# Output-weight products on VectorE, the last product by tiles, and a new order of the steps

## The edit

The products of the output weights are made by VectorE: TensorE spreads the two attention vectors over all partitions (`spread` 5), ScalarE copies them to a free tile (`arows5`), and `dots5` multiplies and sums them with the raw weight rows, four instructions for each of four blocks. The last product and the addition are made by tiles, tile 0 in bank B and tile 1 in bank A, and each tile is stored on its own. Four waits and a counter that other waits imply are left out. The scheduler's model has new durations and arrival times and extra delays for some pairs of steps (`LINK`); its tables of fitted numbers start again from zero, and the fillers are placed anew.

```diff
-         [("cols1", 0)] + [("wa", H1 + n) for n in range(H1)] + [("cols5", 0)] + ...
+         [("cols1", 0)] + [("dots5", c) for c in range(H1)] + [("cols5", 0)] + ...
-         [("whi", 0)] + [x for h in range(H1) for x in (("wcopy", H1 + h), ("split5", h))] +
+         [("whi", 0)] + [("arows5", 0)] + [("split5", h) for h in range(H1)] +
-         [("wturn", 0)] + [x for n in range(H1, 2 * H1) for x in (("wt", n), ("wdot", n))] +
+         [("wturn", 0), ("spread", 5)] +
...
-URGENT = {"x2": (56548431, 44888896, 4661205, 32280149),
+URGENT = {"x2": (6262246, -908393, 5089567, 512078), "x1": (4925958, -3111572, -4647253, 1360410),
...
+LINK = {("score", "smax"): 174, ("leak", "logit"): 100, ("smax", "spturn"): 92, ("spturn", "sprob"): 86,
...
 def delay(step, then):
-    return times(step)[1] + HOP.get(STEPS[step[0]][0] + STEPS[then[0]][0], 0)
+    return times(step)[1] + HOP.get(STEPS[step[0]][0] + STEPS[then[0]][0], 0) + LINK.get((step[0], then[0]), 0)
...
-WARM = {(SETUP, "aturn", 0): 11, (SETUP, "spread", 0): 3, (SETUP, "aturn", 2): 7, (0, "turn", 0): 9,
-        (0, "proj", 0): 11, (SETUP, "wdot", 3): 2, (1, "proj", 1): 3, (3, "mix", 0): 4, (0, "msg", 0): 17,
-        (1, "score", 2): 6, (3, "nbr", 0): 7, (1, "spturn", 3): 9, (2, "spturn", 3): 6, (0, "spturn", 0): 1,
-        (0, "spturn", 2): 3, (0, "spturn", 4): 2, (3, "score", 6): 3, (3, "score", 7): 7, (0, "oturn", 0): 6}
+WARM = {(SETUP, "spread", 0): 1, (SETUP, "aturn", 2): 6, (0, "turn", 0): 3, (0, "proj", 0): 15, (2, "dst", 0): 3,
+        (1, "mix", 0): 6, (3, "mix", 3): 6, (3, "eturn", 4): 15, (0, "turn", 4): 4, (3, "up", 0): 4,
+        (2, "msg", 0): 2, (2, "q", 0): 7, (0, "spturn", 1): 5, (3, "turn", 4): 2, (2, "score", 1): 2,
+        (0, "spturn", 3): 4, (2, "spturn", 0): 1, (3, "spturn", 2): 4, (2, "spturn", 5): 1, (1, "spturn", 7): 2}
...
+                def arows5(*_):
+                    act.wait_ge(set_pe, nth("spread", 5))
+                    act.activation(aOb[:, :, :], two(SET_BANK["spread", 5]), ACT.Copy).then_inc(set_act, 1)
...
+                def dots5(_, c):
+                    if c == 0:
+                        dve.wait_ge(w_in["W5"], w_counts["W5"])
+                        dve.wait_ge(set_act, nth("arows5"))
+                        dve.wait_ge(set_pe, nth("wdot", H1 - 1))
+                    dots([(WA5[:, t, j:j + 1], raw5[:, t, :], aOb[:, j, :]) for t in range(K * c, K * c + K) for j in range(2)])
+                    dve.sem_inc(set_dve, 1)
...
-                def store(s, _):
-                    sp.wait_ge(done[s], 1)
-                    sp.dma_start(rows(out, s), XO[s]).then_inc(stored, 16)
+                def store(s, t):
+                    sp.wait_ge(done[s], t + 1)
+                    sp.dma_start(rows(out, s)[:, t, :], XO[s][:, t, :]).then_inc(stored, 16)
...
-                def finish(s, _):
-                    dve.wait_ge(xb_up[s], 3)
-                    dve.wait_ge(product[s], WO)
-                    dve.tensor_tensor(XO[s], two(bankB[s]), XB[s][:, :, :], ALU.add).then_inc(done[s], 1)
+                def finish(s, t):
+                    if t == 0:
+                        dve.wait_ge(xb_up[s], 3)
+                    dve.wait_ge(product[s], WO + t)
+                    dve.tensor_tensor(XO[s][:, t, :], AB[s][1 - t][:, 0:D], XB[s][:, t, :], ALU.add).then_inc(done[s], 1)
...
                 def smax(s, h):
                     dve.wait_ge(score_up[s], h + 1)
-                    if h >= 2:
-                        dve.wait_ge(prob_up[s], GATS + h - 1)
-                    dve.sem_inc(reducing, 1)
...
                 def score(s, h):
...
-                    else:
-                        pe.wait_ge(smax_up[s], h)
+                    elif h == 1:
+                        pe.wait_ge(smax_up[s], 1)
...
-                def wo(s, _):
-                    pe.wait_ge(o_up[s], 1)
-                    pe.wait_ge(set_act, nth("whi", 7))
-                    for t in range(T):
-                        for k in range(K):
-                            last = pe.matmul(bankB[s][:, t * D:(t + 1) * D], OT[s][:, k, t * P:(t + 1) * P], woT[:, k, :],
-                                             start=(k == 0), stop=(k == K - 1))
+                def wo(s, t):
+                    if t == 0:
+                        pe.wait_ge(o_up[s], 1)
+                        pe.wait_ge(set_act, nth("whi", 7))
+                    for k in range(K):
+                        last = pe.matmul(AB[s][1 - t][:, 0:D], OT[s][:, k, t * P:(t + 1) * P], woT[:, k, :],
+                                         start=(k == 0), stop=(k == K - 1))
                     last.then_inc(product[s], 1)
```

More of the change, by code:

```diff
@@ L79 @@
     "D": [("dots0", 0), ("lo0", 0), ("adjf", 0), ("mask", 0), ("deg", 0)] + [("wa", n) for n in range(H1)] +
-         [("cols1", 0)] + [("wa", H1 + n) for n in range(H1)] + [("cols5", 0)] + [("wlo", 2), ("wlo", 3), ("wlo", 4), ("wlo", 5), ("wlo", 6), ("bob", 0), ("bias", 0)],
+         [("cols1", 0)] + [("dots5", c) for c in range(H1)] + [("cols5", 0)] + [("wlo", 2), ("wlo", 3), ("wlo", 4), ("wlo", 5), ("wlo", 6), ("bob", 0), ("bias", 0)],
     "A": [("acols", 0), ("split0", 0), ("acols", 2)] + [x for h in range(H1) for x in (("wcopy", h), ("split1", h))] +
-         [("whi", 0)] + [x for h in range(H1) for x in (("wcopy", H1 + h), ("split5", h))] +
+         [("whi", 0)] + [("arows5", 0)] + [("split5", h) for h in range(H1)] +
          [("whi", n) for n in range(2, 8)] + [("acols", 1), ("gbet", 0)],
     "P": [("aturn", 0), ("spread", 0), ("aturn", 2)] + [x for n in range(H1) for x in (("wt", n), ("wdot", n))] +
-         [("wturn", 0)] + [x for n in range(H1, 2 * H1) for x in (("wt", n), ("wdot", n))] +
+         [("wturn", 0), ("spread", 5)] +
          [("wturn", n) for n in range(2, 8)] + [("aturn", 1), ("bvo", 0), ("brows", 0), ("brows", 1)],
@@ L88 @@
 }
-SET_TIMES = {"adjf": 335, "dots0": 1640, "lo0": 675, "mask": 480, "deg": 1260, "wlo": 650, "lo1": 1280, "wa": 110, "cols1": 300,
-             "bias": 900, "cols5": 324, "wt": 480, "wdot": 480, "wcopy": 478, "bob": 335, "split0": 520, "whi": 478, "split1": 520,
+SET_TIMES = {"adjf": 335, "dots0": 1640, "lo0": 675, "mask": 480, "deg": 1260, "wlo": 650, "lo1": 1280, "wa": 110, "dots5": 1600, "arows5": 478, "cols1": 300,
+             "bias": 900, "cols5": 324, "wt": 480, "wdot": 880, "wcopy": 478, "bob": 335, "split0": 520, "whi": 478, "split1": 520,
              "split5": 520, "wturn": 480, "bvo": 1590, "lo5": 1225, "acols": 75, "gbet": 478,
@@ L93 @@
 STEPS.update({name: (e, SET_TIMES[name], SET_TIMES[name] + 110) for e in SET_STEPS for name, _ in SET_STEPS[e]})
[L95 to L99, removed]
+ARRIVE = {"adjf": 8500, "split0": 5150, "dots0": 5150, "split5": 16800, "dots5": 16800, "bvo": 22100}
+ARRIVE_W1 = (11060, 11700, 12700, 13350)
+ARRIVE_TURN = {0: 8500, 2: 16900, 3: 18600, 4: 19300, 5: 20700, 6: 20700, 7: 21400}
+ARRIVE_ROWS = (3800, 22100, 6500)
+ARRIVE_X = (3650, 6950, 10300, 22900)
 COPY_ON_D = {(s, h) for s in range(SLOTS) for h in range(H3) if h % 2}
@@ L110 @@
 BESIDE = 0
-TOGETHER = 90973670
+TOGETHER = 15951677
 LOUD = ("elo", "gb", "gain", "lo1", "lo5")
-SHARED = {"logit": 0.45, "pnorm": 0.45, "elast": 0.5, "elu": 0.15}
-FAVOUR = (-38344133, -11992659, -5876647, -5195524)
+SHARED = {"logit": 0.45, "pnorm": 0.45, "elast": 0.5, "elu": 0.15, "dots5": 0.6}
+FAVOUR = (1887789, -2792128, 1418581, 15851177)
 NONE = (0,) * SLOTS
-URGENT = {"x2": (56548431, 44888896, 4661205, 32280149),
[L119 to L183, removed]
+URGENT = {"x2": (6262246, -908393, 5089567, 512078), "x1": (4925958, -3111572, -4647253, 1360410),
+          "v": (4627172, 2028686, 3898899, 407428), "oT": (3629269, 574125, -176261, -3025185),
+          "spturn": (3256364, 1118123, -3745023, -3842543),
[3 rows of a table added]
+          "pvals": (2246024, 1990214, -3002522, 1713332), "leak": (2175600, -19544, 7928859, 3770753),
+          "done": (2119906, 3966678, 127777, -2391460), "mlo": (1612146, 7836368, 4779617, 7498983),
+          "pturn": (1477700, 79059, 1486818, 3404836), "ysum": (1370970, 5701249, -493377, 1001939),
+          "coefd": (1315358, 7398738, -1583791, -334330),
+          "norm": (1282890, 2543560, -3310597, -1901979), "onorm": (1273831, 348826, 1075531, 3752551),
+          "put": (946964, -2285114, 2613933, 469673), "elo": (937601, 1085519, -2908450, -1072338),
+          "vals": (805689, -6161171, 679953, 4157754), "sdp": (551770, 3697841, -1655336, -4147833),
+          "dst": (296377, 1497403, -1732717, 3477470), "spvals": (151904, -646922, 3017441, -1704086),
+          "msg": (57610, -2476356, 4436311, 1149784), "turn": (17884, 7513371, 1052345, 2541301),
+          "klo": (-74115, 2145252, -1013310, -2216303), "elu": (-243679, 1386089, -2778163, 694653),
+          "proj": (-430176, 1582251, -7161117, 184845),
+          "pnorm": (-531928, -2093682, 2373751, -3270621), "x0": (-608681, -4312438, 763133, 3804505),
```

(100 more changed lines are left out.)

## The computation

```python
h = relu(ln(x));  x = x + gat(h, W0, a_src, a_dst)          # one head, leaky slope 0.2
h = relu(ln(x));  e = [elu(gat_n(h, W_heads[n], a_heads[n])) for n in range(4)]   # slope 0.01
                  o = elu(gat(concat(e), W_out, a_out))
                  x = x + ln(relu(o @ w1 + b1) @ w2 + b2 + o) * gamma + beta
h = relu(ln(x));  x = x + deg * (h @ Wi.T + b) + adj @ (h @ Wj.T)
h = relu(ln(x));  x = x + attention(h, 8 heads, mask adj) @ Wo.T + bo

def gat(h, W, a):
    Wh = h @ W
    e = leaky(Wh @ a[:O] + (Wh @ a[O:]).T)        # = h @ (W @ a[:O]) + ...
    return softmax(where(adj, e, -inf)) @ Wh
```

## Where the time went without the edit

| | before |
|---|---|
| median of 3 runs | 276.27 us (275.70 to 277.18) |
| profiled execution, its own time | 276.73 us |
| profiled execution, span of its slowest core | 274.9 us |
| spans of all cores | 271.8 to 274.9 us |
| TensorE matmul busy | 255.4 us (93%) |
| VectorE busy | 199.4 us (73%) |
| ScalarE busy | 182.4 us (66%) |
| GpSimd busy | 83.5 us (30%) |
| granted TensorE clock, mean of the shown core | 0.988 |

### Its profile

One profiled execution on the slowest core, in us unless ns is written; L12 is line 12 of the kernel. 1 busy time (PEld: TensorE's weight loads), 2 busy tenths in 40 slices (PEclk: granted clock), 3 DMA queues, 4 the chain that ended last, 5 costly groups with the idle time before them and its releaser, 6 DMA issues.

```text
span 274.9 us, 5540 instructions; the slowest of 8 cores (271.8 to 274.9 us)
## 1 busy us (share of the span) xinstructions
PE 255.4 (93%) x1830; PEld 220.9 (80%) x1830; DVE 199.4 (73%) x646; ACT 182.4 (66%) x479; POOL 83.5 (30%) x152
## 2 busy tenths in 40 slices
PE   7899899999998999999999899899899999999983
PEld 6798788878887988898897697789778898776863
DVE  2957832658988897977895749786778877787562
ACT  3587947676968699658836735464487649989550
POOL 2162543002222404450466535496433300000000
PEclk9999959999999999999999999999999999999999
DMA  6993000000000000000000000008750049610002
GB/s 154 282 311 100 0 0 2 0 2 1 0 2 0 1 5 0 0 2 0 1 2 0 0 2 1 1 2 188 154 117 1 4 106 208 149 41 4 32 6 79
DMA packets 10707, 13.49 MB, mean 49 GB/s; under 512 B 1169, under 2 KB 7350, under 8 KB 10678
## 3 DMA queue, kind: packets, MB, share of 16 engines
q1 hardware_dynamic: 10630, 13.12, 18.9%
q10 hardware_dynamic: 48, 0.01, 0.0%
HBM read 5.79 MB, written 1.05 MB: 25 GB/s over the span
## 4 chain that ended last, share of the span: by engine, by line
PE 52%; DVE 17%; ACT 14%; issue 9%; DVEq 4%; POOL 2%; POOLq 1%; ACTq 0%
PE bankA L1433 9%; PE bankB L1433 7%; PE bankB L1520 6%; ACT PLAIN L940 5%; PE bankA L1536 3%; PE bankB L1662 3%; PE bankA L1533 3%; PE bankB L1533 3%; ACT HN L909 2%; DVE LG L1180 2%; PE bankB L1623 2%; PE bankA L1641 2%; DVE LG L1171 2%; PE bankA L1555 1%; DVE PLAIN L1141 1%
## 5 line engine op out<-in xcount | busy, mean ns | idle before, releaser
L835 POOL TENSOR_TENSOR STACKS<-EL,STACKS 128x256 fp32r<-128x256 f32 x24 | 18.2, 782 | 69.3 <-ACT STACKS L987 69.3
L940 ACT ACTIVATE PLAIN<-LG,NMX 128x256 f32<-128x256 f32 x48 | 23.9, 503 | 5.6 <-DVE NMX L1180 5.5
L1180 DVE CUSTOM_DVE_ANT_0 LG<-LG,LK 128x256 f32<-128x256 f32 x48 | 22.5, 508 | 4.6 <-ACT LK L932 4.1
L909 ACT ACTIVATE HN<-PLAIN,NMR,RS 128x256 f32<-128x256 f32 x32 | 17.4, 594 | 8.7 <-POOL NMR L804 8.7
L932 ACT ACTIVATE LK<-LG 128x512 f32<-128x512 f32 x24 | 15.0, 628 | 9.0 <-DVE LG L1171 8.9
L1520 PE MATMUL bankB<-ident,PR 128*128 128x128 f32 x128 | 18.6, 277 | 1.6 <-DVE SMX L1320 1.4
L954 ACT ACTIVATE PR<-LG,SMX 128x256 f32<-128x256 f32 x32 | 15.9, 500 | 5.6 <-PE bankB L1520 5.2
L802 POOL TENSOR_TENSOR RS<-VE,minus_half 128x2 f32<-128x2 f32 x20 | 14.5, 724 | 15.7 <-DVE NM L1133 13.0
L966 ACT ACTIVATE PT<-bankB 128x512 f32<-128x512 f32 x32 | 18.6, 585 | 0.9 <-PE bankB L1520 0.8
L1536 PE MATMUL bankA<-UNDER,PT 128*128 128x256 f32 x64 | 17.4, 419 | 0.5 <-ACT PT L966 0.5
L1520 PEld LDWEIGHTS bankB<-ident,PR 128*128 128x128 f32 x128 | 14.0, 140 | 4.6 <-issue 3.9
(11 more groups left out here) (248 smaller groups left out, 816.0 us busy)
## 6 DMA issues: line engine op xcount, KB each, us to landing
STACKS<-PARTS SPq DMA_DIRECT2D x48, 128.0 KB, 2.5
PLAIN<-in_x SPq DMA_DIRECT2D x4, 256.0 KB, 5.2
UNDER<-in_L_gnn_W_heads SPq DMA_DIRECT2D x4, 256.0 KB, 8.2
UNDER<-in_L_gnn_W_out SPq DMA_DIRECT2D x1, 1024.0 KB, 10.2
out_dram<-UNDER SPq DMA_DIRECT2D x4, 256.0 KB, 2.4
UNDER<-in_L_gnn_W SPq DMA_DIRECT2D x1, 512.0 KB, 9.0
UNDER<-in_L_gnn_W SPq DMA_DIRECT2D x1, 256.0 KB, 4.2
LK<-in_adj SPq DMA_DIRECT2D x1, 256.0 KB, 6.5
```

The source lines that it names most:

```text
L909: ins = act.activation(HN[s][:, t, :], src[s][:, t, :], f, bias=NMR[s][:, t:t + 1], scale=RS[s][:, t:t + 1])
L940: ins = act.activation(PR[s][:, t, :], LG[s][:, t, :], ACT.Exp, bias=NMX[s][:, t:t + 1], scale=-1.0, accum_out=SUM[g % 2][s][:, t:t + 1])
L1180: ins = dve.tensor_tensor_reduce(out=LG[s][:, t, :], in0=LG[s][:, t, :], in1=LK[s][:, t, :], scale=-SLOPE[g], scalar=3.0e38, op0=ALU.add, ...
```

## Measured

New time over old: 0.9748, so faster.

| | before | after |
|---|---|---|
| median time | 275.99 us (4 runs) | 269.24 us (269.08 to 269.54, 4 runs) |
| ratio | | 0.9748, 95% interval 0.9725 to 0.9772 |
| span of the slowest core | 274.9 us | 267.5 us |
| TensorE matmul busy | 255.4 us | 245.6 us |
| VectorE busy | 199.4 us | 202.9 us |

The change saves 6.75 us. From the page of the kernel after: its span, its busy times and the transfers of the result (bytes of one, median us to landing).

The account below looks back on a forecast made before the run. The prediction took TensorE to bound the kernel where the change acts, 34 to 60 us. Its sum was 276.3 - 4 + 0.5 + 0.5 - 0.35, or 273.0 us, with a range of 269 to 278.5 us.

Parts of the forecast that it names:

- the main term: Output-weight turns and small products leaving TensorE: 4.75 us on the chain of waits after 32 us, counted as 4 us.
- a net 3 us: Moving the output-weight products: 4 us gained, less 0.5 us for the spread and 0.5 us for steps held behind blocks.
- TensorE is busy 25.85 of 26 us: From 34 to 60 us TensorE was taken as the limit, so work leaving it there should shorten the time.
- The new order is neutral in the mean: New step order with other filler transposes: expected neutral in the mean, uncertain by some 4 us.
- The last addition by tiles: At the end, half the 0.69 us addition runs under the last product, saving about 0.35 us; smaller store maybe more.
- Sixteen instructions of 422 ns on VectorE: VectorE's new multiply-and-sum work, 6.8 us in blocks of four, was expected to fit mostly into its idle time.
- The allowance: A charge of 0.5 us for steps held behind a block of the new VectorE instructions.
- The way to end slower: TensorE idle at a stage change or 34 to 60 us longer at lower clock: about 279 us; slower's chance 0.25.

## Looking back

### Why the prediction was wrong

The forecast was faster, 273.0 us, with a range of 269 to 278.5 us; the kernel takes 269.24 us. The direction held and the range did too, but the gain was 6.75 us where about 3.3 us were forecast, and the sum had its parts wrong. That the direction held for the main term was luck: its 4 us came only with the new order, which the sum had counted as neutral.

The measured gain has three parts. The move of the output weights' products to VectorE together with the new order is the main one: it took the kernel from 273.2 us (waits out, tiles in) to 269.2 us, some 4 us, where the sum had a net 3 us. The four waits and the counter that other waits imply, taken out alone, brought 2.0 us (ratio 0.9926), where the sum had nothing. The last product, addition and store by tiles, alone, brought 0.6 us (0.9978), where it had 0.35 us.

- **TensorE is busy 25.85 of 26 us, so work that leaves it shortens the time; 4.75 us of that work stand on the chain of waits, 4 us are gained.** This step failed. With the products moved and the old order held, the kernel took 276.42 us, ratio 0.9999. Being busy and on the chain did not make this work the limit: the next work of TensorE, the first product of the second layer, was not ready before 38.6 us whether the turns stood ahead of it or not, as its normed input was written until 38.45 us with them, and until 38.56 us without them and with VectorE's new blocks out of its way. With the products moved and nothing else, TensorE's busy time from 26 to 40 us fell from 12.83 to 8.04 us, and it waited, 3.2 us of it for that input.
- **The new order is neutral in the mean.** This failed as well, for a reason that neither part shows alone. With waits out and tiles in, and the products kept on TensorE, the new order took 273.38 us against 273.19 us for the old one (ratios 0.9896 and 0.9899, each known to within 0.003 to 0.006): no difference seen. With the products on VectorE it took 269.24 us against 273.58 us. The new order brings the second layer's first product from 38.6 to 34.4 us, and then TensorE has work that the output weights' turns would delay: with them back in the new order the layer's second product started at 40.77 us, without them at 36.31 us.
- **The implied waits.** The sum had no term for them, and gave no reason. They measured 2.0 us, about a third of the gain, and are the largest part of what the forecast fell short by. The counter, an instruction that VectorE ran ahead of each of 56 reductions, shows only 0.05 us, but where it stands on the chain the reduction started 0.20 us behind its score, and 0.02 us behind once counter and waits were out. Whether all of the 2.0 us came this way, or some by TensorE's waits that were taken out with them, was not parted.
- **The last addition by tiles saves about 0.35 us, the smaller store a little more.** Right in kind: the addition went from 0.69 to 0.42 us, and the part alone measured 0.6 us (0.1 to 1.2 us). On the eight cores of the kernel after, the span ends 2.1 to 2.3 us behind the last addition, against 2.8 to 3.8 us before.
- **Sixteen instructions of 422 ns on VectorE, mostly in idle time, 0.5 us for steps held back.** The price was right (median 418 to 420 ns). The allowance depends on the places: with the products moved alone, a block held an addition back and the second layer's first product started 1.2 us later (39.8 against 38.6 us); and in the kernel with everything but the order changed, moving the blocks to later places took the time from 273.6 us (ratio 0.9894) to 275.2 us (0.9947). What they cost in the new order was not measured by itself.
- **The way to end slower: TensorE left idle, followed by the lower clock.** This happened in the old order. With everything but the order changed, core 0 waited 1.90 us at 30 us, and eight products soon behind it ran at half the granted clock (0.50, the 1.2 GHz level), 3.78 us in place of 1.99 us. In the new order all eight cores of the profiled execution show 1.000.

The trace shows where the new order gets the second layer ready earlier: in it slot 0 runs ahead of the others, and its first-layer addition starts at 26.10 us on core 0, while in the order of before slots 0 and 1 go through the first layer side by side, and the first such addition, that of slot 1, starts at 29.47 us. What makes the scheduler choose so (its fitted numbers, the extra delays or the durations of its model) was not tried, nor the fillers by themselves, nor the order's part behind 60 us.

### What to carry to other kernels

A piece of work on the chain of waits is only worth its time if what comes behind it is ready: before taking it out, look for when the inputs of the next step arrive by their own chain. In a list-scheduled kernel, test a move with the order held and with the order made anew, as the two can be worth nothing apart and a lot together. And where a bookkeeping instruction stands between a producer and a reduction on the chain, look at the gap between the two and not at the instruction's own time: 0.05 us was shown here where, with the wait beside it, 0.18 us were lost.

### What the runs showed of the hardware that was not expected

The same eight products of the first layer, with the same idle times ahead of them, ran at either clock. The granted clock on core 0 of the kernel with everything but the order changed:

```profile
34.00:36.00 2.00, 2.00 (x6) 1.55 (x6) 1.93 (x11) 0.99 (x2) 1.78 (x4) 0.50 0.00 0
```

Its timeline shows what they took:

```profile
33.15 3.78 PE L1673 MATMUL bankA<-UNDER,PT 128*128 128x256 f32 x8 [0.69 <-ACT PT L1103]
```

The same eight products took 1.99 us at full clock on core 0 of the kernel that also had VectorE's blocks of products a step or two later, behind idle times of the same length (1.90 and 0.69 us in the first, 1.89 and 0.69 us in the second). So a like wait was followed by the lower clock in one execution and not in the other. Such differences also stand between the cores of one execution: with everything but the order changed, their mean clocks were 0.981 to 0.994.

Two of the new instructions on VectorE took 1.40 and 1.41 us in place of 0.42 us. In the kernel after (core 6) they ran from 33.71 to 36.4 us, while GpSimd, from 33.47 us on, made three instructions of the low parts of the output weights in 4.03 us. The Trainium skill's page "SBUF — State Buffer", in its section "SBUF: two separate sides", says that a VectorE operation with two SBUF inputs and a GpSimd operation that reads SBUF take their shared ports in turn, each for a whole instruction. The trace agrees: what was lost, 1.0 us each, is within one of GpSimd's instructions (4.03 us / 3 = 1.34 us), and a third slow one (1.22 us, from 40.74 us on) began beside the fourth of them (40.50 us, 1.19 us). The blocks' other thirteen instructions, which began while none of these four ran on GpSimd, took 0.39 to 0.43 us.
